# Second attention of a two-layer adaLN block: softmax sums through a ones column, products turned back and divided with queries on partitions

## The chip, the cores and the metric

The kernel runs on the eight cores of one Trainium2 chip, each with one sequence of 256 tokens by 128 channels, with the same weights and the same program and no exchange between them. The metric is the device time of the slowest core in microseconds; less is better.

## The reference

Per core, two layers. Everything up to the second attention (layer norm, attention with 16 heads of 64, a mixture of 8 experts) is as before and isn't touched. What matters here:

```python
h = layernorm(x) * (1 + ca) + sa
# second attention: 16 heads of 8, in 4 groups that share keys and values, 256 tokens
Xr = rope(h); Q, K, V = Xr @ W_q.T, Xr @ W_k.T, Xr @ W_v.T
scores = einsum('bghsd,bgtd->bghst', Q, K) / sqrt(8) + triu(ones, 1) * -1e9
out = einsum('bghst,bgtd->bghsd', softmax(scores), V)
x = x + ga * (out.reshape(b, s, 128) @ W_o.T)
h = layernorm(x) * (1 + cb) + sb
# then 4 layers of: top 2 of 4 experts, each layernorm -> 128x512 -> gelu -> 512x128
x = x + gb * experts(h)
```

## The kernel before

Tokens are treated in two halves of 128, called h = 0 and 1 (a token sees only keys at or before it, so half 0 has 128 keys, half 1 has 256). Each engine runs a queue of its own, written out by hand in `build`; semaphores order them among each other. The order of the lines in each engine's function is the order in which the work runs.

The second attention is the class `Attention1`. Its scores stand with queries on partitions. A batch is one PSUM bank of them: four heads of 128 keys in half 0 (4 batches), two heads of 256 keys in half 1 (8 batches). For one batch (h, n):

- TensorE, `pe_scores` (L1001): the products of queries and keys, into one of two banks.
- VectorE, `dve_mask` (L1014, L1015): adds the mask, scales, finds the row minimum, and writes to one of two buffers.
- ScalarE, `act_exps` (L1025): the exponential, with the row sum as accumulated output.
- VectorE, `dve_normalise` (L1049, L1041): the reciprocal of the sums and the multiplication of the probabilities, head by head; GpSimd, `pool_normalise`, takes some of the heads (L1041).
- TensorE, `pe_turn` (L1068): four transposes, so that keys stand on partitions. ScalarE, `act_turned` (L1075), copies the result out; VectorE does so for the last batch (L1082).
- TensorE, `pe_heads` (L1099), once for two batches: values times probabilities, channels on partitions, in one bank for the half.

After the last pair of a half the bank is copied (`act_heads` L1107, `dve_heads` L1112), four accumulated matmuls (`pe_out`, L1117; eight passes, since an fp32 matmul runs in two) multiply by W_o, which is laid out with zeros between the groups, and `dve_x` (L1123) adds the gated result to x. Then the second experts begin (`Experts1`): `pe_enter` (L1211) turns x so that tokens stand on partitions, `dve_enter_stats` (L1136 to L1140), a power on GpSimd (L1144) and `dve_enter` (L1148, L1223, L1225) normalise and modulate it; then the first layer's own norm with `pe_turn` (L1246), `pe_logits` (L1269), the router on VectorE (L1279 to L1285, L243 to L254, later L271 to L289), and the experts themselves: `pe_up` (L1298), gelu on ScalarE (L1308), `pe_down` (L1324), `dve_bias` (L1340) and `dve_weigh` (L1352).

Half 0's first batches run inside the loop of the first experts for half 1 (units u = 0 to 11: `e0.pe_up` L821, ScalarE L830, VectorE L838 and L842, `e0.pe_down` L853); the scores stand at units 5, 7, 8 and 10, the exponentials behind, the transposes four units behind the scores. Then comes the norm of half 1, and then the eight batches of half 1, into which half 0's output, its entry to the experts and the first item of the experts (item 0 is half 0 of the first layer, expert units g = 0 to 3) are woven. `keep_warm` (L138) puts matmuls on zeros into TensorE's queue, two per batch; they compute nothing. Behind half 1's last batch the queue holds `pe_up(1)`, `pe_out(1)`, `pe_up(2)`, `pe_enter(1)`, `pe_down(0)`, `pe_up(3)`, `pe_down(1)`, `pe_down(2)`.

## Time and profile before

| | before |
|---|---|
| median of 3 runs, us | 239.15 (238.16 to 241.88) |
| profiled execution, us | 240.63 |
| its span on the slowest core, us | 238.8 |
| TensorE busy, matmuls | 220.7 us, 92% |
| VectorE busy | 164.6 us, 69% |
| ScalarE busy | 113.3 us, 47% |
| GpSimd busy | 73.3 us, 31% |

In the page and the trace PE is TensorE, DVE is VectorE, ACT is ScalarE, POOL is GpSimd. The profile is one execution; its own time is that of its slowest core with what lies around the span. The second attention of half 1 lies between 148 and 171 us of the span. A row of the timeline has start, duration, engine, line, operation, output and input with their sizes, the count of instructions merged, and in brackets how long the engine idled before it and what released it. Matmuls are pipelined, so a row's duration runs on into the next row. The granted clock is the share of full speed that TensorE was given: 1.00 is 2.4 GHz, 0.50 is 1.2 GHz.

### The profile page before, as it was taken

To read this page: it belongs to the slowest core of one execution; us is meant where nothing else is said; L and a number is where in the kernel's file an instruction comes from. 1 tells how busy PE (TensorE), PEld (TensorE's weight loads), DVE (VectorE), ACT (ScalarE), POOL (GpSimd) and SP (SyncE) were. 2 spreads that over 40 slices of the span, in tenths; PEclk is the share of its full clock that TensorE was granted. 3 is DMA by queue.
4 is the path that set the end of the run, shared out by engine and by line. 5 is a ranking of instruction groups with operands and counts; after the bars stand their busy time and mean duration, and the time that the engine had idled before them with its cause. 6 is when DMAs were issued, how large, how long until landed. Compare 5 with 4: busy or idle time off the path is not lost.

```text
span 238.8 us, 5323 instructions; the slowest of 8 cores (235.9 to 238.8 us)
## 1 busy us (share of the span) xinstructions
PE 220.7 (92%) x1873; PEld 193.6 (81%) x1873; DVE 164.6 (69%) x649; ACT 113.3 (47%) x319; POOL 73.3 (31%) x115
## 2 busy tenths in 40 slices
PE   8998988897989977999999999979879999999995
PEld 7987946564877566999999977858769999999994
DVE  2387576459746699467886875977368776668874
ACT  6522233349514671212134753857534655555662
POOL 4578333003320624003000330244015424523540
PEclk9999999999999999999999999997999988899998
DMA  7879999400700089994000031000000000000000
GB/s 153 166 195 199 202 244 371 188 0 8 275 0 1 3 291 305 299 338 178 0 4 0 4 108 67 4 0 0 3 0 1 3 1 3 0 4 0 0 14 11
DMA packets 8361, 21.75 MB, mean 91 GB/s; under 512 B 1712, under 2 KB 6064, under 8 KB 7568
## 3 DMA queue, kind: packets, MB, share of 16 engines
q1 hardware_dynamic: 7616, 20.50, 29.3%
q10 hardware_dynamic: 720, 0.92, 1.7%
q8 instruction: 15, 0.25, 0.4%
q14 instruction: 10, 0.08, 0.1%
HBM read 18.41 MB, written 0.13 MB: 78 GB/s over the span
## 4 chain that ended last, share of the span: by engine, by line
PE 74%; DVE 15%; issue 4%; ACT 4%; POOL 2%; DVEq 0%
PE bank L1298 12%; PE bank L1324 12%; PE bank L821 8%; PE bank L592 7%; PE bank L608 4%; PE bank L138 4%; PE bank L853 3%; PE bank L454 3%; PE bank L499 3%; PE bank L727 2%; PE bank L564 2%; PE bank L1099 2%; DVE logits_probs L1015 2%; PE bank L1068 2%; PE bank L741 2%
## 5 line engine op out<-in xcount | busy, mean ns | idle before, releaser
L1308 ACT ACTIVATE scores<-bank,pars 128x128 f32<-128x128 f32 x128 | 36.4, 370 | 30.2 <-PE bank L1298 30.2
L1324 PE MATMUL bank<-e_w,scores 128*128 128x128 f32 x256 | 35.5, 285 | 1.8 <-DVE scores L1352 1.5
L1298 PE MATMUL bank<-scores,e_w 128*128 128x128 f32 x256 | 35.7, 285 | 0.0
L1324 PEld LDWEIGHTS bank<-e_w,scores 128*128 128x128 f32 x256 | 32.6, 200 | 2.4 <-issue 1.8
L1298 PEld LDWEIGHTS bank<-scores,e_w 128*128 128x128 f32 x256 | 32.3, 199 | 0.2 <-issue 0.2
L821 PE MATMUL bank<-qk,e_w 128*128 128x128 f32 (+1 forms) x192 | 26.0, 278 | 0.0
L821 PEld LDWEIGHTS bank<-qk,e_w 128*128 128x128 f32 (+1 forms) x192 | 22.9, 182 | 0.7 <-issue 0.3
L592 PE MATMUL bank<-e_w,mlp_w 128*128 128x256 f32 (+4 forms) x88 | 20.7, 357 | 2.9 <-DVE e_w L579 1.5
L830 ACT ACTIVATE rope_parts<-bank 128x256 f32<-128x256 f32 (+1 forms) x24 | 9.1, 379 | 26.9 <-PE bank L821 22.2
L574 ACT ACTIVATE e_w<-bank 64x256 f32<-64x256 f32 (+4 forms) x22 | 7.4, 337 | 28.2 <-PE bank L564 28.2
L592 PEld LDWEIGHTS bank<-e_w,mlp_w 128*128 128x128 f32 x88 | 14.1, 189 | 8.0 <-ACT e_w L574 5.4
L1025 ACT ACTIVATE logits_probs<-logits_probs 128x128 f32<-128x128 f32 (+1 forms) x32 | 14.2, 445 | 5.9 <-DVE logits_probs L1015 5.9
L1252 POOL TENSOR_SCALAR scores<-scores,pars 128x128 f32<-128x128 f32 x24 | 10.9, 459 | 19.8 <-DVE scores L1259 19.8
L138 PE MATMUL bank<-spare 128*128 128x128 f32 x80 | 15.9, 343 | 1.0 <-DVE spare L1640 1.0
L662 POOL TENSOR_TENSOR logits_probs<-logits_probs,inv_row_sum 128x256 f32<-128x256 f32 (+5 forms) x8 | 7.9, 993 | 26.7 <-DVE inv_row_sum L669 26.7
L1041 POOL TENSOR_SCALAR logits_probs<-logits_probs 128x128 f32<-128x128 f32 (+1 forms) x9 | 7.1, 794 | 28.7 <-DVE logits_probs L1049 28.7
L1352 DVE SCALAR_TENSOR_TENSOR scores<-bank,r_comb,scores 128x128 f32<-128x128 f32 x30 | 10.4, 347 | 7.6 <-PE bank L1324 7.0
L579 DVE COPY e_w<-bank 64x256 f32<-64x256 f32 (+4 forms) x22 | 8.3, 379 | 10.0 <-PE bank L564 9.7
L138 PEld LDWEIGHTS bank<-spare 128*128 128x128 f32 x80 | 13.6, 245 | 1.9 <-DVE spare L1640 1.0
L600 ACT ACTIVATE hidden<-bank,cols 128x512 f32<-128x512 f32 (+4 forms) x22 | 13.1, 595 | 1.4 <-PE bank L592 1.4
L608 PE MATMUL bank<-hidden,mlp_w 128*64 128x256 f32 (+4 forms) x88 | 12.6, 366 | 0.8 <-ACT hidden L600 0.8
L467 DVE TENSOR_TENSOR e_w<-bank,rope 128x1024 f32<-128x1024 f32 x8 | 9.8, 1224 | 4.8 <-PE bank L454 4.7
(177 smaller groups left out, 446.7 us busy)
## 6 DMA issues: line engine op xcount, KB each, us to landing
e_w<-in_e_w SPq DMA_DIRECT2D x4, 2048.0 KB, 19.4
e_w<-in_e_w SPq DMA_DIRECT2D x4, 960.0 KB, 12.3
e_w<-kerple_shifted SPq DMA_DIRECT2D x2, 1024.0 KB, 11.6
a_w<-in_a_w SPq DMA_DIRECT2D x1, 1041.0 KB, 7.8
e_w<-in_w_qk SPq DMA_DIRECT2D x4, 256.0 KB, 7.5
e_w<-in_b_rows SPq DMA_DIRECT2D x1, 1024.0 KB, 6.0
e_w<-kerple_shifted SPq DMA_DIRECT2D x2, 256.0 KB, 4.0
w_v_o<-in_w_v SPq DMA_DIRECT2D x1, 512.0 KB, 15.5
```

Source lines behind the costliest of these rows:

```text
L138: pe.matmul((k.spare_ps if bank is None else bank)[:, 0:P], k.spare, k.spare, start=True, stop=True)
L467: dve.tensor_tensor(self.parts[:, g % 2], places, tables, ALU.mult).then_inc(self.rope_parts, 1)
L592: mm = pe.matmul(side_by_side(self.hid_ps[n % 2][:, a * w:a * w + w], STEPS[n]), weights, step_columns(values, STEPS[n]), start=True, stop ...
L600: act.activation(self.hid[:, n % 2, 0:2 * w], self.hid_ps[n % 2][:, 0:2 * w], ACT.Gelu, bias=self.cols[:, 3:4])\
L608: mm = pe.matmul(self.step_ps(n)[64 * half:64 * half + 64, 0:w], self.w2, self.hid[:, n % 2, half * w:half * w + w], start=False, stop=Tru ...
L821: mm = pe.matmul(self.up_place(h, u)[:, j, a, :], self.w[:, e, c0:c0 + n], self.xe[:, e, :], start=True, stop=True)
L1025: op = act.activation(self.probs[:, at % self.SLOTS, cols], self.masked[:, at % self.MASKED, cols], ACT.Exp, scale=-1.0, bias=self.low[:, ...
L1252: return eng.tensor_scalar(self.xe[:, g % self.XS, :], src, self.par(l, e), self.par(l, E1 + e), ALU.mult, ALU.add)
L1298: mm = pe.matmul(self.h_ps[g % self.UPS][:, P * fc:P * fc + P], self.w[:, i // HALVES, e, P * fc:P * fc + P], self.xe[:, g % self.XS, :], ...
L1308: op = act.activation(self.hid[:, g % self.HS, fc, :], self.h_ps[g % self.UPS][:, P * fc:P * fc + P], ACT.Gelu, bias=self.par(i // HALVES, ...
L1324: mm = pe.matmul(self.y_ps[g % 2][:, 0:P], self.hid[:, g % self.HS, fc, :], self.w[:, i // HALVES, e, F1 + P * fc:F1 + P * fc + P], start= ...
L1352: dve.scalar_tensor_tensor(dst, y, comb, self.acc, ALU.mult, ALU.add).then_inc(self.tw_done, 1)
```

## The change

The values get a ninth column of ones (`pool_zero`), so that `pe_heads` gives each head's sum of unnormalised probabilities beside the product. The normalisation of the probabilities on VectorE and GpSimd and the accumulated output of the exponential are gone. After the last pair, the product is copied out, turned back with queries on partitions (`pe_back`), its sums inverted and the eight channels of each head multiplied (`dve_scaled`), packed to 128 channels, turned again (`pe_turn_o`), copied (`act_o`), and multiplied by W_o in one matmul (`pe_out`). Half 0 does this at batches 0 to 2 of half 1. Half 1 does it in two sides of two columns of heads each, which need two more banks; the first side is ready after six of its batches.

The queues are rewritten around it: the two early transposes of half 0 stand three units behind their scores, those of half 1 two batches behind and not three; three fillers a batch and not two; the entering multiplications of half 0 go to GpSimd (`enter`); statistics and apply of item 0 move to batches 6 and 7, the router behind the last masks; the first bias moves ahead of half 1's x, and `pe_down(0)` ahead of `pe_out(1)`.

```diff
     def pool_zero(self, pool, after):
         pool.memset(self.v, 0.0).then_inc(self.v_zeroed, 1)
+        pool.wait_ge(self.v_zeroed, 1)
+        pool.memset(self.v[:, :, :, D1:D1 + 1], 1.0).then_inc(self.v_zeroed, 1)
...
-                                bias=self.low[:, h, p:p + 1], accum_out=self.tot[:, h, p:p + 1])
+                                bias=self.low[:, h, p:p + 1])
...
     def pe_turn(self, pe, h, n):
         at = self.count(h, n)
-        pe.wait_ge(self.normed, at + 1)
-        if self.pool_heads(h, n):
-            pe.wait_ge(self.normed_pool, n + 1 if h == 0 else self.NB[0] + self.POOL_BATCHES.index(n))
+        pe.wait_ge(self.exp_done, at + 1)
...
+    def dve_unscaled(self, dve, h, side):
+        cols = self.side_columns(h, side)
+        dve.wait_ge(self.pv_done, self.pairs_until(h, side))
+        since(dve, self.back_done, h)
+        dve.tensor_copy(self.unscaled[:, cols], self.pv_ps[h][side][:, cols]).then_inc(self.unscaled_out, 1)
+    def pe_back(self, pe, h, side):
+        rs = self.SIDES[h][side]
+        pe.wait_ge(self.unscaled_out, h + side + 1)
+        for r in range(rs.start, rs.stop):
+            mm = pe.transpose(self.back_ps[h][side][:, P * r:P * r + P], self.unscaled[:, P * r:P * r + P], self.k.ident)
+        mm.then_inc(self.back_done, 1)
+    def dve_scaled(self, dve, h, side):
...
+        dve.wait_ge(self.back_done, h + side + 1)
+        dve.reciprocal(inv, back[:, :, :, D1]).then_inc(self.inverted, 1)
+        dve.wait_ge(self.inverted, h + side + 1)
+        since(dve, self.o_turned, h)
+        dve.tensor_tensor(o, back[:, :, :, 0:D1], inv.unsqueeze(3).broadcast_to([P, G1, rs.stop - rs.start, D1]), ALU.mult)           .then_inc(self.o_scaled, 1)
+    def pe_turn_o(self, pe, h):
+        pe.wait_ge(self.o_scaled, 2 * h + 1)
+        pe.transpose(self.o_ps[h], self.o.rearrange("p n d -> p (n d)"), self.k.ident).then_inc(self.o_turned, 1)
+    def act_o(self, act, h):
+        act.wait_ge(self.o_turned, h + 1)
...
+        act.activation(self.o_t, self.o_ps[h], ACT.Copy).then_inc(self.o_out, 1)
     def pe_out(self, pe, h):
         pe.wait_ge(self.o_out, h + 1)
-        for r in range(R1):
-            mm = pe.matmul(self.qo_ps[h][:, 0:P], self.w_o[:, r, :], self.o[:, P * r:P * r + P], start=(r == 0), stop=(r == R1 - 1))
-        mm.then_inc(self.wo_done, 1)
+        pe.matmul(self.qo_ps[h][:, 0:P], self.w_o, self.o_t, start=True, stop=True).then_inc(self.wo_done, 1)
...
-            if u - 4 in A1_SCORES:
-                a1.pe_turn(pe, 0, A1_SCORES.index(u - 4))
+            if u - 3 in A1_SCORES[:2]:
+                a1.pe_turn(pe, 0, A1_SCORES.index(u - 3))
...
-        for n in range(a1.NB[1] + 4):
+        for n in range(a1.NB[1] + 3):
...
+            if n < a1.NB[1]:
+                keep_warm(pe, k, 3, b[0] if n else b[5])
```

TensorE at the end of the loop of the first experts, of the kernel before: the last `pe_down` rows, and among them the second early transpose (L1068), behind the last `pe_up` (L821 with 96 rows):

```order
L853 MATMUL bank<-qk,e_w_last 128x128 x2
L1001 MATMUL bank<-a_k,a_q 128x128 x4
L821 MATMUL bank<-qk,e_w 96x128 x4
L853 MATMUL bank<-qk,e_w 128x128 x2
L1068 MATMUL bank<-cols,logits_probs 128x128 x4
```

The same place in the kernel of the change, whose transposes of probabilities are L1044 and whose scores are L1005:

```order
L853 MATMUL bank<-qk,e_w_last 128x128 x2
L1044 MATMUL bank<-cols,logits_probs 128x128 x4
L1005 MATMUL bank<-a_k,a_q 128x128 x4
L821 MATMUL bank<-qk,e_w 96x128 x4
L853 MATMUL bank<-qk,e_w 128x128 x4
```

The transpose has moved from behind the last `pe_up` to ahead of the scores in front of it.

TensorE behind half 1's last batch, before; L1099 is the last `pe_heads`, L1117 `pe_out`, L1211 `pe_enter`, L1298 and L1324 the experts' up and down:

```order
L1099 MATMUL bank<-qk,logits_probs 32x128 x8
L1298 MATMUL bank<-scores,e_w 128x128 x4
L1117 MATMUL bank<-logits_probs,a_w 128x128 x4
L1298 MATMUL bank<-scores,e_w 128x128 x4
L1211 MATMUL bank<-cols,x 128x128
L1324 MATMUL bank<-e_w,scores 128x128 x4
L1298 MATMUL bank<-scores,e_w 128x128 x4
L1324 MATMUL bank<-e_w,scores 128x128 x8
```

The same place in the change; L1077 is `pe_heads`, L1108 `pe_back`, L1123 `pe_turn_o`, L1132 `pe_out`, L1225 `pe_enter`, L1314 and L1340 up and down:

```order
L1077 MATMUL bank<-qk,logits_probs 32x128 x8
L1314 MATMUL bank<-scores,e_w 128x128 x4
L1108 MATMUL bank<-cols,logits_probs 128x128 x2
L1123 MATMUL bank<-cols,logits_probs 128x128
L1340 MATMUL bank<-e_w,scores 128x128 x4
L1132 MATMUL bank<-logits_probs,a_w 128x128
L1314 MATMUL bank<-scores,e_w 128x128 x4
L1225 MATMUL bank<-cols,x 128x128
L1314 MATMUL bank<-scores,e_w 128x128 x4
L1340 MATMUL bank<-e_w,scores 128x128 x8
```

`pe_back` and `pe_turn_o` have come in, `pe_out` is one matmul, and `pe_down(0)` stands ahead of it, so that one `pe_up` and one `pe_down` are left between `pe_enter` and `pe_down(2)`.

VectorE at the same time, in the change: copy of the first side (L1101), copy of the last turned batch, reciprocal and product (L1116, L1119), then the router, then the second side:

```order
L1101 COPY logits_probs<-bank 128x256
L1058 COPY qk<-bank 128x512
L1116 RECIPROCAL logits_probs<-bank 128x4x2
L1119 TENSOR_TENSOR logits_probs<-bank,logits_probs 128x4x16
L1295 TENSOR_TENSOR e_sigma<-token_plus_eps,token_rstd 128x1
L1297 SCALAR_TENSOR_TENSOR e_shift<-scores,token_mean_var,pars 128x4
L1301 SCALAR_TENSOR_TENSOR r_values<-bank,e_sigma,e_shift 128x4
L243 MAX r_best<-r_values 128x8
L248 COPY r_replaced<-r_best 128x2
L254 MATCH_REPLACE r_left<-r_replaced,r_values 128x16
L1101 COPY logits_probs<-bank 128x256
L1116 RECIPROCAL logits_probs<-bank 128x4x2
```

Before, that queue held the copy of the last turned batch and the copy of the whole bank (L1082, L1112) there, with the router ahead of both:

```order
L1285 SCALAR_TENSOR_TENSOR r_values<-bank,e_sigma,e_shift 128x4
L243 MAX r_best<-r_values 128x8
L248 COPY r_replaced<-r_best 128x2
L254 MATCH_REPLACE r_left<-r_replaced,r_values 128x16
L1049 RECIPROCAL logits_probs<-logits_probs 128x2
L1041 TENSOR_SCALAR logits_probs<-logits_probs 128x256 x2
L1049 RECIPROCAL logits_probs<-logits_probs 128x2
L1041 TENSOR_SCALAR logits_probs<-logits_probs 128x256 x2
L1082 COPY qk<-bank 128x512
L1112 COPY logits_probs<-bank 128x512
```

The router has moved behind the last masks, between the two sides of half 1's output.

## Rows read from the trace of the kernel before

**Rows 1.** The spans of the cores and their mean granted clock.
```profile
core 0: 236.0 us, clock 0.986
core 3: 238.8 us, clock 0.977
core 5: 238.0 us, clock 0.986
```
**Rows 2.** Windows: length, each engine's busy time, TensorE's granted clock, DMA.
```profile
core 3: us, PE busy (x) PEld busy (x) DVE busy (x) ACT busy (x) POOL busy (x), PEclk, DMA share, GB/s
148.00:158.00 10.00, 10.00 (x79) 8.01 (x77) 8.49 (x48) 6.86 (x24) 2.74 (x3) 1.00 0.01 2
160.20:163.80 3.60, 3.60 (x17) 3.42 (x18) 3.50 (x19) 2.54 (x9) 1.48 (x3) 0.53 0.00 0
169.00:182.00 13.00, 10.97 (x100) 10.38 (x100) 8.64 (x35) 4.59 (x17) 2.33 (x5) 1.00 0.00 1
191.00:208.00 17.00, 17.00 (x133) 17.00 (x132) 11.32 (x49) 8.73 (x32) 6.67 (x13) 0.83 0.00 1
...
core 0: us, PE busy (x) PEld busy (x) DVE busy (x) ACT busy (x) POOL busy (x), PEclk, DMA share, GB/s
163.80:169.00 5.20, 4.68 (x40) 3.74 (x36) 0.68 (x2) 3.60 (x8) 0.00 (x0) 0.81 0.00 0
```
**Rows 3.** TensorE's timeline on core 3.
```profile
137.34 0.60 PE L1068 MATMUL bank<-cols,logits_probs 128*128 128x128 f32 x4
...
148.32 0.51 PE L1001 MATMUL bank<-a_k,a_q 24*128 24x256 f32 x4
...
153.47 0.60 PE L1068 MATMUL bank<-cols,logits_probs 128*128 128x128 f32 x4
154.00 0.50 PE L1001 MATMUL bank<-a_k,a_q 24*128 24x256 f32 x2
154.43 0.71 PE L138 MATMUL bank<-spare 128*128 128x128 f32 x4
...
157.01 1.07 PE L1099 MATMUL bank<-qk,logits_probs 128*32 128x128 f32 x16
...
160.16 0.45 PE L1246 MATMUL bank<-cols,scores 128*128 128x128 f32 x1 [1.65 <-DVE scores L1148]
...
171.56 1.06 PE L1117 MATMUL bank<-logits_probs,a_w 128*128 128x128 f32 x8
...
173.35 0.27 PE L1211 MATMUL bank<-cols,x 128*128 128x128 f32 x1
...
177.76 1.13 PE L1324 MATMUL bank<-e_w,scores 128*128 128x128 f32 x8 [1.47 <-DVE scores L1352]
```
**Rows 4.** TensorE's timeline on core 5.
```profile
148.31 0.51 PE L1001 MATMUL bank<-a_k,a_q 24*128 24x256 f32 x4
...
179.57 1.13 PE L1324 MATMUL bank<-e_w,scores 128*128 128x128 f32 x8 [1.47 <-DVE scores L1352]
```
**Rows 5.** TensorE's timeline on core 0.
```profile
146.06 0.50 PE L1001 MATMUL bank<-a_k,a_q 24*128 24x256 f32 x4
...
177.55 1.13 PE L1324 MATMUL bank<-e_w,scores 128*128 128x128 f32 x8 [1.46 <-DVE scores L1352]
```
**Rows 6.** Groups by line and shape, 139 to 182 us: count, busy, mean ns, idle.
```profile
L1025 ACT ACTIVATE logits_probs<-logits_probs 128x256 f32<-128x256 f32 x16 | 8.0, 500 | 4.3 <-DVE logits_probs L1015 4.3
L1015 DVE CUSTOM_DVE_ANT_0 logits_probs<-bank,a_w 128x256 f32<-128x256 f32 x16 | 6.1, 420 | 1.2 <-issue 1.2
L1025 ACT ACTIVATION_READ_ACCUMULATOR logits_probs<-logits_probs 128x1 f32 x20 | 3.7, 186 | 0.0
L1041 POOL TENSOR_SCALAR logits_probs<-logits_probs 128x256 f32<-128x256 f32 x3 | 3.3, 1085 | 11.3 <-DVE logits_probs L1049 11.3
```
**Rows 7.** VectorE's timeline on core 3.
```profile
163.40 0.24 DVE L1279 TENSOR_TENSOR e_sigma<-token_plus_eps,token_rstd 128x1 f32<-128x1 f32 x1
...
164.62 0.16 DVE L254 MATCH_REPLACE8 r_left<-r_replaced,r_values 128x16 f32<-128x16 f32 x1
...
176.81 0.35 DVE L1340 SCALAR_TENSOR_TENSOR scores<-e_w,r_comb,scores 128x128 f32<-128x128 f32 x1
177.27 0.35 DVE L1352 SCALAR_TENSOR_TENSOR scores<-bank,r_comb,scores 128x128 f32<-128x128 f32 x1
```

More of the change, by code:

```diff
@@ L880, in __init__ @@
         self.turned = k.qk_place[:, 0:self.TURNED * BANK].rearrange("p (n t) -> p n t", n=self.TURNED)
-        self.low, self.tot, self.inv, self.wait_cell = (later.take([P, HALVES, H1]) for _ in range(4))
-        self.o = later.take([P, BANK])
+        self.low, self.wait_cell = (later.take([P, HALVES, H1]) for _ in range(2))
+        self.inv = later.take([P, HALVES, G1, R1])
+        self.unscaled, self.o, self.o_t = later.take([P, BANK]), later.take([P, H1, D1]), later.take([P, P])
         b = k.bank
@@ L1089, in pe_heads @@
             pe.wait_ge(self.q_ready, self.PARTS * (h + 1))
+        if h == 1 and n == 3:
+            pe.wait_ge(self.o_scaled, 1)
         if first + 2 == sum(self.NB):
@@ new lines, in side_columns, with pairs_until, act_unscaled @@
+    def side_columns(self, h, side):
+        rs = self.SIDES[h][side]
+        return slice(P * rs.start, P * rs.stop)
+    def pairs_until(self, h, side):
+        return self.NB[0] // 2 if h == 0 else (self.NB[0] + self.NB[1]) // 2 - 1 + side
+    def act_unscaled(self, act, h, side):
+        cols = self.side_columns(h, side)
+        act.wait_ge(self.pv_done, self.pairs_until(h, side))
+        act.activation(self.unscaled[:, cols], self.pv_ps[h][side][:, cols], ACT.Copy).then_inc(self.unscaled_out, 1)
@@ L1545, in _ @@
         a1.pool_zero(pool, (a0.turn_done, len(a0.TURNS)))
-        for n in range(a1.NB[0] - 1):
-            a1.pool_normalise(pool, 0, n)
         norms[1].pool_root(pool, AT_A1)
-        a1.pool_normalise(pool, 1, 0)
         e1.norm.pool_root(pool, e1.enter_turn(0), 0)
-        a1.pool_normalise(pool, 1, 2)
-        a1.pool_normalise(pool, 1, 3)
+        e1.enter(pool, 0)
         e1.norm.pool_root(pool, e1.item_turn(0), 0)
@@ L1626, in _ @@
         a1.act_round(act, 1)
[L1627 to L1628 removed]
+        a1.act_unscaled(act, 0, 0)
+        for n in range(a1.NB[1] + 1):
             if n < a1.NB[1]:
                 a1.act_exps(act, 1, n)
[L1631 removed]
+            if n == 1:
+                a1.act_o(act, 0)
+            if n == a1.NB[1]:
                 setup.act_table(act, ACT.Gelu)
[L1633 to L1635 removed]
+            if n >= 2:
+                a1.act_turned(act, 1, n - 2)
+        e1.act_gelu(act, 0)
+        a1.act_o(act, 1)
+        for g in range(1, NG):
             e1.act_gelu(act, g)
@@ L1790, in _ @@
         a1.dve_split(dve, 1)
-        for n in range(a1.NB[1] + 2):
-            if n < a1.NB[1]:
-                a1.dve_mask(dve, 1, n)
-            if n >= 2:
-                a1.dve_normalise(dve, 1, n - 2)
-            if n == 1:
+        for n in range(a1.NB[1]):
+            a1.dve_mask(dve, 1, n)
+            if n == 0:
+                a1.dve_scaled(dve, 0, 0)
+            if n == 2:
                 a1.dve_x(dve, 0)
@@ L2017, in _ @@
         a1.pe_scores(pe, 1, 0)
-        for n in range(a1.NB[1] + 4):
+        for n in range(a1.NB[1] + 3):
             if n + 1 < a1.NB[1]:
                 a1.pe_scores(pe, 1, n + 1)
+            if n < a1.NB[1]:
+                keep_warm(pe, k, 3, b[0] if n else b[5])
             if n == 0:
+                a1.pe_back(pe, 0, 0)
+            if n == 1:
+                a1.pe_turn_o(pe, 0)
+            if n == 2:
                 a1.pe_out(pe, 0)
-            if n == 2:
+            if n == 3:
                 e1.pe_enter(pe, a1, 0)
-            if n == 6:
+            if n == a1.NB[1]:
                 e1.pe_turn(pe, 0)
-            if n == 7:
-                e1.pe_logits(pe, 0)
-            if n < a1.NB[1]:
-                keep_warm(pe, k, 2)
-            if 0 <= n - 3 < a1.NB[1]:
-                a1.pe_turn(pe, 1, n - 3)
-            if n == a1.NB[1]:
-                e1.pe_up(pe, 0)
-            if n >= 5 and n % 2 == 1:
-                a1.pe_heads(pe, 1, n - 4)
-            if n == a1.NB[1] + 3:
-                e1.pe_up(pe, 1)
+            if 0 <= n - 2 < a1.NB[1]:
+                a1.pe_turn(pe, 1, n - 2)
+            if n == a1.NB[1] + 1:
+                e1.pe_up(pe, 0)
+                pe.wait_ge(e1.x_kept, 1)
+                a1.pe_back(pe, 1, 0)
+                e1.pe_logits(pe, 0)
+            if n >= 4 and n % 2 == 0:
+                a1.pe_heads(pe, 1, n - 3)
+        e1.pe_up(pe, 1)
+        a1.pe_back(pe, 1, 1)
+        a1.pe_turn_o(pe, 1)
+        e1.pe_down(pe, 0)
         a1.pe_out(pe, 1)
@@ L2043, in _ @@
         e1.pe_enter(pe, a1, 1)
-        e1.pe_down(pe, 0)
         e1.pe_up(pe, 3)
```

124 lines of the change are left out of this document (48 added, 76 removed).

## Prediction

> **What bounds the kernel now.** I read five views in this order. First the spans of the cores: the slowest, core 3, takes 238.8 us and the page's execution as a whole 240.63 us, so 1.8 us lie around the span [rows 1]. Core 5 takes 238.0 us, core 0 236.0 us. The reader is to see that the slowest core is not slow for the same reason in each case. Core 3 ran its experts from 191 to 208 us at a granted clock of 0.83 [rows 2]; core 5 has a mean clock as high as core 0's, and is late by 2.26 us already at the first scores of half 1 of the second attention (148.31 against 146.06, L1001), which it keeps to the end [rows 4, 5].
>
> Then the chain that ended last, which from the second attention on stays on TensorE for most of its length. Behind 178 us only the second experts' matmuls are left, in the same number and order before and after. So an edit of the second attention is worth what it moves the last point at which TensorE waits there: `pe_down(2)` (L1324), which starts at 177.76 us on core 3, waits for VectorE's L1352, and is called Z here; the first scores of half 1 (L1001, 148.32) are called S [rows 3]. S to Z takes 29.44 us on core 3, 31.26 on core 5 and 31.49 on core 0 [rows 3 to 5]. The cores run one program, so the difference of 2 us is clock.
>
> Then TensorE's timeline in that stretch: it waits 1.65 us before L1246, the experts' `pe_turn(0)`, and 1.47 before Z [rows 3]. Then the windows: from 148 to 158 TensorE is busy without a gap at a granted clock of 1.00, the 2.4 GHz level; right behind the 1.7 us wait the rows show 0.53 from 160.2 to 163.8, nearly all of it the 1.2 GHz level, and core 0 still shows 0.81 over 163.8 to 169 [rows 2].
>
> **The change, part by part.**
>
> *End of the loop of the first experts.* The second of the two early transposes of half 0 stood behind the last `pe_up` and stands ahead of it now. A row of TensorE runs on into the next one by some 0.1 to 0.17 us (153.47 + 0.60 against 154.00), so this one takes 0.43 of its 0.60 us [rows 3]. Behind that `pe_up` hang ScalarE's tanh, VectorE's gate, the last mask, and x, for which the norm of half 1 waits. TensorE has no wait in that loop, so the total of its work up to there is the same but this chain starts 0.43 later: +0.4 us. The divisions taken from VectorE and GpSimd there ran beside TensorE: nothing. Nothing else between x and S changes on the chain: 148.32 becomes 148.75.
>
> *Softmax.* Per batch VectorE loses a reciprocal and one or two multiplies, GpSimd nine multiplies in all, ScalarE the read of the accumulator (0.186 us behind each exponential, half of it hidden), so two heads take 0.8 us on ScalarE for 1.0 [rows 6]. VectorE is left with two masks a batch (0.42 each, 0.7 to 0.8 us a batch) [rows 6] and the small chain of half 0. Before, that queue held the 1.7 us wait; now TensorE's own queue is longer than either.
>
> *TensorE's queue.* In rows, scores of a batch take 0.43, two fillers 0.54 of their 0.71, a transpose of four 0.53 where scores follow, a pair of `pe_heads` 1.0 of its 1.07 [rows 3]. There are three fillers now: 0.76. `pe_out` drops from eight passes (171.56, 0.89 of its 1.06) to two, 0.11; `pe_back` adds 0.44 and 0.22, `pe_turn_o` 0.11 twice. The sum of TensorE's work from S to Z grows by 8 x 0.22 (fillers) + 0.66 + 0.22 - 2 x 0.78 = 1.1 us. I then walked the new order through with the waits beside it (times as if S stayed at 148.32; the 0.4 comes last). Scores of batch 2 start at 150.1, of 3 at 151.5, 4 at 153.3, 5 at 155.2, 6 at 157.8, 7 at 159.5; transposes 5 at 162.8 and 7 at 165.1, `pe_up(0)` 165.5, the last heads 166.8 to 167.8. The masks on VectorE, with its own waits for `pe_back`, for the output matmul and for the entering transpose (about 0.6, 1.0 and 0.9 us), end at 149.6, 151.4, 152.1, 154.1, 156.3, 157.6, 159.3 and 161.0. Scores n needs mask n-2: batch 3 has its mask just in time (151.4 for 151.5), the others have 1 us or more to spare. The two entering multiplies that go to GpSimd (0.5 us each, if a 128-column one is half of the 1.085 of 256 columns [rows 6]) are ready at 158.0, before VectorE gets to the statistics on them at 159.2. The experts' first transpose comes at 163.2 and its input is ready at 161.2. So the 1.7 us wait goes, and only some 0.1 to 0.3 at transpose 5's copy stays.
>
> *The tail.* `pe_up(1)` ends at 168.7. `pe_back(1, 1)` waits for VectorE's copy, which stands behind the whole router chain (seven small instructions, 163.40 to 164.78, 1.35 us) [rows 7] and so ends at 169.0: a wait of 0.45. `pe_turn_o` then waits for reciprocal and product: 0.8. Then `pe_down(0)`, out, `pe_up(2)` and `pe_enter(1)` at 172.1. From `pe_enter` (173.35 before) to Z (177.76) runs a chain over VectorE and GpSimd of 4.41 us, out of which one step leaves, the bias (L1340, 176.81 to 177.27): 3.95 [rows 3, 7]. Only `pe_up(3)` and `pe_down(1)` lie beside it now (1.8 us with the enter, where `pe_down(0)` made it 2.8), so the wait at Z grows from 1.5 to about 2.1 us. Z starts at 172.1 + 3.95 = 176.05, and S to Z takes 27.7 us.
>
> *The sum.* On core 3: 29.44 - 27.7 - 0.4 = 1.3 us less, 240.63 to 239.3. On core 5: 31.26 - 27.7 - 0.4 = 3.1 less; on core 0 3.3 less. The new walk has no low clock in it, and that is where the 2 us between the cores come from. The three runs of before have their median 1.5 us under the profiled execution, at a span of about 237.4 us, which an execution without the 0.83 stretch gives (core 5 has 238.0, core 0 236.0); there the saving is core 5's or core 0's. So 239.15 - 3.2 = 236.0 us if TensorE keeps its clock behind Z.
>
> *Whether it does.* Cores 3 and 0 lost it about the wait of 1.7 us [rows 2], and the stretch that holds the 1.5 us before Z and the matmuls behind it has 1.00 throughout [rows 2]. The new wait at Z, 2.1 us, with 1.25 us in two pieces shortly ahead, is longer than both. What it costs if the clock falls: before, 160.2 to 163.8 holds 3.6 us at the low level and the same work takes half of that at the high one, 1.7 to 1.8 us [rows 2]. Behind Z all work is TensorE's, so it is paid in full. The Trainium skill, TensorE: Matmul & The Clock Gate, section The HAM clock gate, says that the slow clock is the default and that TensorE's own recent activity is what releases it; by that rule the fillers guard the batches, and a longer wait further back gives the gain away again. The trace agrees at 160 us (0.53 behind the wait); it has no wait of 2.1 us between dense matmuls. I take it that the clock falls once: 239.15 - 3.2 + 1.75 = 237.7 us.
>
> **The rivals.**
> A, the forecast: the batches go without a wait, the clock falls once behind Z. 237.7 us, own range 236.8 to 238.8. Chance 0.5.
> B, the clock holds behind Z: 236.0 us. For it: at Z the neighbours are full 128-column matmuls, and 1.5 us did nothing there; against it, the length. Chance 0.25.
> C, the gain is lost in the batches: VectorE has three new waits in its queue ahead of masks, and batch 3 has no slack. If each costs TensorE what VectorE waits (2.5 us), S to Z is 30.2 and the old low stretch likely comes back with it: between 238.5 and 240 us, no change. It decides where VectorE falls over 1 us behind my walk. Chance 0.18.
> D, slower: the clock falls at the two waits around 169 us too, and stays low for two stretches behind Z, as on core 0. That costs three stretches, 5.2 us, against 3.2 gained: 241.2 us. It decides if the two waits at 169 come to more than 1.7 us together. Chance 0.07.
> That the change does nothing but add work (fillers, `pe_back`) would be C.
>
> **How the numbers follow.** The bounds: if no wait and no low clock is left on core 5 and Z's wait is 1.5 as before, 235.4; with C in full 240. A stretch at 0.83 like core 3's on the slowest core leaves only 1.3 of the 3.1 and costs about 1.8 against the point. The range 235.4 to 239.8 takes in A, B and most of C, and leaves out D and C's upper end, under 0.2. Faster by over 2% (about what a measurement of this kernel can tell from no change) needs under 234.4 us, more than B gives: 0.07. Slower by over 2% needs over 243.9, more than D: 0.04, for an execution in which D meets the 0.83 stretch. The rest 0.89.
>
> **What would show it.** In the profile of the changed kernel: x of the first experts 0.4 us later against its loop (the last `pe_up` behind the transpose); no wait of TensorE over 0.5 us between the first scores of half 1 and `pe_up(0)`, and granted clock 1.00 there; two waits of 0.4 to 0.9 us at `pe_back(1, 1)` and `pe_turn_o(1)`; one of about 2 us before `pe_down(2)`, and a low granted clock behind it on most cores; S to Z 27.7 us plus what the clock takes. Waits of VectorE over 1.5 us ahead of a mask, or TensorE waiting at `pe_scores`, would prove C; a clock of 1.00 behind Z would prove B. I am wrong altogether if VectorE's chain from `pe_enter` to Z isn't about 4 us.

## The result and the profile after

| | before | after |
|---|---|---|
| median, us | 239.8 (20 runs) | 238.23 (237.43 to 240.67, 20 runs) |
| ratio to before, 95% interval | | 0.9952 (0.9933 to 0.9971) |
| profiled execution, us | 240.63 | 240.51 |
| its span on the slowest core, us | 238.8 | 238.7 |
| span, median over all cores and runs, us | 236.2 | 235.15 |
| span of a run's slowest core, median, us | 238.0 | 236.45 |
| TensorE busy | 220.7 (92%) | 219.5 (92%) |
| VectorE busy | 164.6 (69%) | 158.0 (66%) |
| ScalarE busy | 113.3 (47%) | 110.6 (46%) |
| GpSimd busy | 73.3 (31%) | 67.1 (28%) |

The change makes the kernel half a per cent faster: the interval of the ratio lies below 1, but the change is within 2%. The two rows of spans have, for the kernel before, the runs that stood beside the experiments. The three runs that stood beside the kernel had their median at 239.15, the twenty taken with the change at 239.8, so the predicted saving of 1.45 us is met by one of 1.2 (the ratio) to 1.6 us (the medians).

First the cores of the profiled execution of after (span, mean granted clock), which answer to [rows 1]:
```profile
core 0: 234.6 us, clock 0.992
core 1: 235.6 us, clock 0.999
core 2: 235.3 us, clock 0.991
core 3: 235.1 us, clock 0.992
core 4: 238.7 us, clock 0.992
core 5: 235.6 us, clock 1.000
core 6: 236.0 us, clock 0.999
core 7: 234.3 us, clock 0.991
```
Seven cores end 2.7 to 4.4 us before core 4. What they do between S (now L1005) and Z (now L1340) is in TensorE's timeline, here core 0's; the wait of 1.65 us of [rows 3] is gone:
```profile
147.78 0.51 PE L1005 MATMUL bank<-a_k,a_q 24*128 24x256 f32 x4
...
163.15 0.27 PE L1262 MATMUL bank<-cols,scores 128*128 128x128 f32 x1
...
168.87 0.44 PE L1108 MATMUL bank<-cols,logits_probs 128*128 128x128 f32 x2
169.87 0.33 PE L1123 MATMUL bank<-cols,logits_probs 128*128 128x128 f32 x1 [0.56 <-DVE logits_probs L1119]
...
172.04 0.27 PE L1225 MATMUL bank<-cols,x 128*128 128x128 f32 x1
...
175.92 1.13 PE L1340 MATMUL bank<-e_w,scores 128*128 128x128 f32 x8 [1.82 <-DVE scores L1368]
176.89 0.27 PE L1262 MATMUL bank<-cols,scores 128*128 128x128 f32 x1
177.56 1.13 PE L1340 MATMUL bank<-e_w,scores 128*128 128x128 f32 x8 [0.40 <-DVE scores L1368]
```
S to Z takes 28.14 us on core 0 and 28.14 to 28.16 on every other core, where before it took 29.44 to 31.7. All batches run without a wait. Two waits are left, 0.56 us at `pe_turn_o(1)` and 1.82 at Z; one of 0.40 right behind Z, at `pe_down(3)`, is new. A part of what sets core 4 apart is in the windows on three cores (length, busy times, granted clock, DMA):
```profile
core 3: us, PE busy (x) PEld busy (x) DVE busy (x) ACT busy (x) POOL busy (x), PEclk, DMA share, GB/s
160.00:170.00 10.00, 9.30 (x101) 8.12 (x97) 4.90 (x21) 5.92 (x16) 2.65 (x5) 1.00 0.01 2
178.20:182.00 3.80, 3.46 (x23) 3.27 (x22) 3.05 (x15) 1.70 (x7) 2.83 (x5) 0.76 0.00 0
...
core 0: us, PE busy (x) PEld busy (x) DVE busy (x) ACT busy (x) POOL busy (x), PEclk, DMA share, GB/s
179.40:183.00 3.60, 3.26 (x29) 3.07 (x28) 3.20 (x15) 2.18 (x8) 2.83 (x5) 1.00 0.00 0
...
core 4: us, PE busy (x) PEld busy (x) DVE busy (x) ACT busy (x) POOL busy (x), PEclk, DMA share, GB/s
178.50:181.90 3.40, 3.00 (x20) 2.79 (x20) 2.48 (x10) 0.00 (x0) 0.65 (x2) 0.80 0.00 0
181.90:185.00 3.10, 2.97 (x17) 2.78 (x17) 2.56 (x14) 1.06 (x5) 2.35 (x5) 0.67 0.00 0
```
Behind Z the clock falls on cores 2, 3 and 4 and holds on the other five. Z to the end is 58.71 us on core 0 (234.63 less 175.92) and 60.38 on core 3 (235.13 less 174.75): such a stretch costs 1.66 us. Core 4 pays it and reaches S only at 150.31, where the other cores reach it at 146.60 to 149.17. Two things ahead of the changed code make it so late.

The first shows at the first projections of the program, on core 0 before, and below it on core 5 before (TensorE's timeline):
```profile
8.21 2.05 PE L454 MATMUL bank<-h,e_w 128*128 128x128 f32 x16
```
```profile
9.69 4.49 PE L454 MATMUL bank<-h,e_w 128*128 128x128 f32 x20
```
On one core 16 matmuls take 2.05 us, on the other 20 take 4.49, 1.75 times as long for each. I take it that core 5 is still at the 1.2 GHz level. Its own windows do not say so, they show a granted clock of 1.00 there; the ground is core 2 of before, whose matmuls are as slow, and whose windows show the low level (its window from 8 to 10 us, then its timeline):
```profile
8.00:10.00 2.00, 2.00 (x11) 2.00 (x11) 0.86 (x5) 1.60 (x3) 1.38 (x1) 0.50 0.87 243
```
```profile
8.35 4.52 PE L454 MATMUL bank<-h,e_w 128*128 128x128 f32 x24
```
Before, cores 3 and 5 are late by 2.2 us at S for this, cores 2 and 7 by 0.9 to 1.1 us. Which cores it meets differs from execution to execution, before and after. In the changed kernel's profile it meets cores 1, 4, 5 and 6 in full.

The second is a halt of TensorE at 43 us, for which the profile shows nothing that it waited for ("issue"; core 4 of after, TensorE's timeline):
```profile
43.01 1.72 PE L499 MATMUL bank<-qk 32*128 32x128 f32 x50 [1.44 <-issue]
```
Halts of 0.34 to 1.73 us at this line, between 39.8 and 43.0 us, stand in 9 of the 112 core traces of all kernels here. One is in the kernel before with the swap shown below, whose code up to S is that of before, so they do not come from the change; their cause stays open. A run's time is that of its slowest core: in 11 of the 14 profiled executions that core reached S at 148.3 us or later, and it pays what it loses behind Z on top.

### The profile page after: what moved, and what is told of

The parts are those of the page before. It is cut to its first block, busy times and chain, and to the rows that moved or that the text cites. A ratio compares the mean times of both kernels' runs of the same rounds, so it can differ in the third digit from the quotient of the medians.

```text
span 238.7 us, 5289 instructions; the slowest of 8 cores (234.3 to 238.7 us)
## 1 busy us (share of the span) xinstructions
PE 219.5 (92%) x1887; PEld 192.2 (81%) x1887; DVE 158.0 (66%) x619; ACT 110.6 (46%) x289; POOL 67.1 (28%) x109
## 4 chain that ended last, share of the span: by engine, by line
PE 80%; DVE 11%; ACT 3%; issue 3%; POOL 1%; DVEq 0%
PE bank L1314 12%; PE bank L1340 12%; PE bank L821 8%; PE bank L592 7%; PE bank L138 6%; PE bank L608 4%; PE bank L853 4%; PE bank L454 3%; PE bank L499 3%; PE bank L1077 3%; PE bank L1005 2%; PE bank L727 2%; PE bank L564 2%; PE bank L1044 2%; PE bank L741 2%
## 5 line engine op out<-in xcount | busy, mean ns | idle before, releaser
L1324 ACT ACTIVATE scores<-bank,pars 128x128 f32<-128x128 f32 x128 | 36.4, 370 | 27.5 <-PE bank L1314 27.5
L1340 PE MATMUL bank<-e_w,scores 128*128 128x128 f32 x256 | 34.4, 279 | 2.5 <-DVE scores L1368 2.2
L1314 PE MATMUL bank<-scores,e_w 128*128 128x128 f32 x256 | 35.3, 283 | 0.0
L1340 PEld LDWEIGHTS bank<-e_w,scores 128*128 128x128 f32 x256 | 31.5, 194 | 3.1 <-issue 2.6
L1314 PEld LDWEIGHTS bank<-scores,e_w 128*128 128x128 f32 x256 | 32.1, 197 | 0.2 <-issue 0.2
L821 PE MATMUL bank<-qk,e_w 128*128 128x128 f32 (+1 forms) x192 | 26.0, 278 | 0.0
L821 PEld LDWEIGHTS bank<-qk,e_w 128*128 128x128 f32 (+1 forms) x192 | 22.9, 182 | 0.7 <-issue 0.3
L138 PE MATMUL bank<-spare 128*128 128x128 f32 x96 | 17.1, 322 | 1.0 <-DVE spare L1656 1.0
L186 POOL TENSOR_TENSOR rstd<-var_plus_eps,neg_half 128x1 f32<-128x1 f32 x6 | 3.3, 551 | 47.8 <-DVE var_plus_eps L182 47.8
L1268 POOL TENSOR_SCALAR scores<-scores,pars 128x128 f32<-128x128 f32 x24 | 10.8, 456 | 21.0 <-DVE scores L1275 21.0
L138 PEld LDWEIGHTS bank<-spare 128*128 128x128 f32 x96 | 14.3, 223 | 2.5 <-DVE spare L1656 1.0
L1368 DVE SCALAR_TENSOR_TENSOR scores<-bank,r_comb,scores 128x128 f32<-128x128 f32 x30 | 10.5, 349 | 6.3 <-PE bank L1340 5.9
L1029 ACT ACTIVATE logits_probs<-logits_probs 128x128 f32<-128x128 f32 (+1 forms) x32 | 12.3, 445 | 4.5 <-DVE logits_probs L1019 4.4
L838 DVE SCALAR_TENSOR_TENSOR rope_parts<-rope_parts,bank 128x256 f32<-128x256 f32 (+1 forms) x24 | 9.9, 414 | 4.9 <-ACT rope_parts L830 4.9
```

What stands on the lines that cost most here:

```text
L138: pe.matmul((k.spare_ps if bank is None else bank)[:, 0:P], k.spare, k.spare, start=True, stop=True)
L821: mm = pe.matmul(self.up_place(h, u)[:, j, a, :], self.w[:, e, c0:c0 + n], self.xe[:, e, :], start=True, stop=True)
L838: dve.scalar_tensor_tensor(self.linear[0:n, at % 2], self.tanh[0:n, at % 2], 1.0, a[:, :, 0, :], ALU.add, ALU.mult)\
L1029: op = act.activation(self.probs[:, at % self.SLOTS, cols], self.masked[:, at % self.MASKED, cols], ACT.Exp, scale=-1.0, bias=self.low[:, ...
L1268: return eng.tensor_scalar(self.xe[:, g % self.XS, :], src, self.par(l, e), self.par(l, E1 + e), ALU.mult, ALU.add)
L1314: mm = pe.matmul(self.h_ps[g % self.UPS][:, P * fc:P * fc + P], self.w[:, i // HALVES, e, P * fc:P * fc + P], self.xe[:, g % self.XS, :], ...
```

## The experiments

Below, "span" is the median over all cores and runs of a kernel; that of the kernel before, run beside each, is 236.2 to 236.3. It moves with what an edit does to every core; the time moves with the worst of eight.

**After again**, no edit.

> The changed kernel again, as the comparison for the other kernels of this call on one chip. Both theories expect what was measured: about 1.5 us under the kernel before in the median, S to Z (from the first scores of half 1 to pe_down(2)) 28.1 us where the clock holds, a wait of 1.8 us before Z, and a low granted clock behind Z on some of the eight cores and not on the others.

238.53 us (12 runs), ratio 0.9959 (0.9929 to 0.9988), span 235.6. S to Z 28.14 to 28.16 on every core; the clock fell behind Z on two of eight. Two cores had the halt at L499, 1.16 and 1.73 us, and one of them was the slowest. The result stands.

**The kernel before with fillers in the place of its wait.**
```diff
             if n == 6:
+                keep_warm(pe, k, 7)
                 e1.pe_turn(pe, 0)
```

> The kernel before with seven fillers (matmuls on zeros, about 1.5 us) in TensorE's queue ahead of the experts' pe_turn(0), where it waits 1.65 us. Nothing else is changed. Theory 1 (most of what the change gave is the clock that no longer falls behind that wait): the wait stays filled, the granted clock stays 1.00 on all cores, S to Z falls from 29.4 to 31.5 us to about 27.8, and the median falls by 1.7 to 3.4 us, as much as the change gave or more. Theory 2 (the gain is the work taken off VectorE and GpSimd and the shorter output matmul): no gain, within 0.5 us of before, since fillers add no useful work.

237.73 us, ratio 0.9933 (0.9907 to 0.996), span 234.5. Seven matmul pairs that compute nothing take the place of the wait and make the kernel faster. TensorE's timeline on core 5, from S to Z, without a wait at L1246 now:
```profile
148.30 0.50 PE L1001 MATMUL bank<-a_k,a_q 24*128 24x256 f32 x4
...
160.15 0.33 PE L1246 MATMUL bank<-cols,scores 128*128 128x128 f32 x1
...
177.03 1.13 PE L1324 MATMUL bank<-e_w,scores 128*128 128x128 f32 x8 [1.47 <-DVE scores L1352]
```
S to Z is 28.72 to 28.74 us on all cores, with no low clock in it. So the 2 us between the cores of before, and on every core 0.7 to 2.9 us of its S to Z (29.44 to 31.7), were clock.

**The kernel before with one swap on GpSimd.**
```diff
         a1.pool_normalise(pool, 1, 2)
-        a1.pool_normalise(pool, 1, 3)
         e1.norm.pool_root(pool, e1.item_turn(0), 0)
+        a1.pool_normalise(pool, 1, 3)
```

> The kernel before with one step moved on GpSimd: the power for the experts' first norm (L1144) ahead of the last multiply of the second attention there (L1041, 1.1 us), which stood in front of it. Theory 1a (the 1.65 us wait is GpSimd's queue order): the root comes 1.0 us earlier, the wait falls to about 0.6 us, the clock then holds on most cores, and the median falls by 1 to 3 us. Theory 2 (the wait is the divisions on VectorE as a whole): VectorE is busy with its next mask and multiplies anyway, the wait falls by less than 0.3 us and the time stays.

236.89 us, ratio 0.9917 (0.9882 to 0.9951), span 233.5. TensorE's timeline on core 0:
```profile
157.69 0.33 PE L1246 MATMUL bank<-cols,scores 128*128 128x128 f32 x1 [0.40 <-DVE scores L1148]
159.64 0.39 PE L1269 MATMUL bank<-pars,scores 128*128 128x4 f32 x2 [0.73 <-DVE scores L1259]
166.38 1.07 PE L1099 MATMUL bank<-qk,logits_probs 128*32 128x128 f32 x16 [0.88 <-DVE qk L1082]
174.58 1.13 PE L1324 MATMUL bank<-e_w,scores 128*128 128x128 f32 x8 [1.47 <-DVE scores L1352]
```
The wait of 1.65 us is 0.40, the clock holds on every core, and S (147.10) to Z takes 27.48 us: less than after's 28.14. The long wait hung on one GpSimd multiply of 1.09 us [rows 6] ahead of a root. This swap brings as much as the whole change: beside it, the changed kernel had 238.53 us and a span of 235.6.

**After with fillers at Z.**
```diff
         e1.pe_down(pe, 1)
+        keep_warm(pe, k, 8, b[0])
         e1.pe_down(pe, 2)
```

> The changed kernel with eight fillers (about 1.7 us) in TensorE's queue ahead of pe_down(2), where it waits 1.8 us. Theory 1 (behind Z the clock falls on some cores and costs each of them 1.7 us): S to Z stays 28.1 to 28.3, the low clock behind Z disappears on all cores, the median falls by 0.3 to 1 us against the changed kernel, since the slowest core is often one of those that had it. Rival (what is late at the end is only the start of the kernel on that core): the median stays within 0.2 us.

237.76 us, ratio 0.9935 (0.9904 to 0.9966), span 234.7. No core has a wait at Z or a low clock behind it, and Z comes no later: it starts 28.16 us after S on core 6, as in the changed kernel. Beside it the changed kernel had 238.53 us and a span of 235.6, so the gain is 0.8 us by these medians and 0.9 by the span, as the first theory had it; the intervals of the two ratios overlap. It is not 1.7 us, since late starters remain and only two or three cores in eight had anything to win.

**After with two fillers a batch.**
```diff
-                keep_warm(pe, k, 3, b[0] if n else b[5])
+                keep_warm(pe, k, 2, b[0] if n else b[5])
```

> The kernel after with two fillers a batch in half 1 instead of three, seven batches and the first, nothing else. A filler takes 0.22 us of TensorE's queue. Theory 1 (between S and Z TensorE's own queue is the pace, VectorE's masks have room): up to the first wait that isn't TensorE's, 8 x 0.22 = 1.8 us go, of which 0.3 to 0.8 come back as waits for masks (batch 3 has the least room), so S to Z falls from 28.15 to between 26.4 and 27.2 us, and the time by about 1.2 us, to about 237 us. Theory 2 (VectorE's masks are the pace already and the fillers stand where TensorE would wait): S to Z stays at 28.1, and waits of 0.2 us or more stand ahead of most scores. Theory 3 (the fillers guard the clock): waits over 1.5 us come up in the batches, a low granted clock stands behind them, and S to Z is 28.5 or more.

```profile
151.67 0.50 PE L1005 MATMUL bank<-a_k,a_q 24*128 24x256 f32 x2 [0.19 <-DVE logits_probs L1019]
```
S to Z is 26.81 us, 1.34 less, and this is the one wait that comes up (TensorE's timeline, core 0, at the scores of batch 3, the batch that the walk had called just in time). TensorE's queue is the pace, and a filler is worth (1.34 + 0.19) / 8 = 0.19 us. The span falls by 2.0 us to 233.15. The time doesn't follow as far as these runs can tell: 238.19 us (8 runs), ratio 0.9911 (0.9868 to 0.9954), runs from 235.65 to 239.02, where the two kernels below that differ from after by little had 238.38 and 238.26 beside it. Three of eight cores lost the clock behind Z, among them a late starter (core 5: span 235.9 beside core 2's 232.1).

**After with `pe_down(0)` nearer to Z.**
```diff
-        e1.pe_down(pe, 0)
-        a1.pe_out(pe, 1)
         e1.pe_up(pe, 2)
+        a1.pe_out(pe, 1)
         e1.pe_enter(pe, a1, 1)
+        e1.pe_down(pe, 0)
```

> The kernel after with pe_down(0) put behind pe_enter(1) (pe_up(2), pe_out(1), pe_enter(1), pe_down(0), pe_up(3), pe_down(1), Z), so that the chain from the entering of half 1 starts earlier and more work of TensorE lies beside it. Theory: Z starts about 0.4 us earlier against S, its wait falls from 1.83 to about 1.1 us, no low granted clock is left behind Z on any core, and the time falls by 0.4 us, and by up to 1.7 more on the core that had the low stretch: median 237.2 to 237.9 us. Rival: the wait only moves (to pe_out(1), which now has pe_up(2) alone between it and the product's copy), is over 1.5 us there, and the low clock follows it: no gain, 238.2 to 238.6.

TensorE's timeline, core 0:
```profile
168.75 0.33 PE L1123 MATMUL bank<-cols,logits_probs 128*128 128x128 f32 x1 [0.56 <-DVE logits_probs L1119]
170.65 0.33 PE L1225 MATMUL bank<-cols,x 128*128 128x128 f32 x1 [0.45 <-DVE x L1137]
174.59 1.13 PE L1340 MATMUL bank<-e_w,scores 128*128 128x128 f32 x8 [0.93 <-DVE scores L1368]
```
S to Z is 27.92 us, only 0.23 shorter, since 0.45 of the wait went to the entering; but the wait at Z is 0.93, and the clock held behind it on all eight cores. 237.5 us, ratio 0.9894 (0.9879 to 0.991), span 234.3. Its four runs lie between 237.25 and 237.62. That the clock behind Z made the spread of the other times is not shown by it: with fillers at Z the clock held too in the profiled execution, and those times went from 237.42 to 239.13.

**After with the early transposes put back,** and ScalarE's copies of them likewise.
```diff
-            if u - 3 in A1_SCORES[:2]:
-                a1.pe_turn(pe, 0, A1_SCORES.index(u - 3))
+            if u - 4 in A1_SCORES:
+                a1.pe_turn(pe, 0, A1_SCORES.index(u - 4))
```

> The kernel after with the two early transposes of half 0 put back to their place behind the last pe_up of the first experts' loop, on TensorE and ScalarE (as before the change). The first term of my sum says +0.4 us for the new place: so S comes 0.4 us earlier, VectorE's wait at L842 and pe_down's wait there (0.48) go or shrink, S to Z stays at 28.15, and the time falls by 0.4. Rival: the norm of half 1 waits for something else, S stays where it is (S less L164 at 8.72 us), and the time stays within 0.1 us.

TensorE's timeline on core 0, before, after and of this kernel, from a matmul 31 us ahead of S that the edit doesn't touch:
```profile
114.53 0.46 PE L164 MATMUL bank<-x,mean_mat 128*128 128x128 f32 x2
...
146.06 0.50 PE L1001 MATMUL bank<-a_k,a_q 24*128 24x256 f32 x4
```
```profile
115.85 0.46 PE L164 MATMUL bank<-x,mean_mat 128*128 128x128 f32 x2
...
137.91 0.71 PE L853 MATMUL bank<-qk,e_w_last 96*128 96x128 f32 x4 [0.48 <-DVE qk L842]
...
147.78 0.51 PE L1005 MATMUL bank<-a_k,a_q 24*128 24x256 f32 x4
```
```profile
116.79 0.46 PE L164 MATMUL bank<-x,mean_mat 128*128 128x128 f32 x2
...
148.28 0.51 PE L1005 MATMUL bank<-a_k,a_q 24*128 24x256 f32 x4
```
31.53, 31.93 and 31.49 us, and within 0.02 of that on every core of the three: the new place costs 0.4, and putting them back returns it; TensorE then no longer waits 0.48 for L842. 238.38 us, ratio 0.9935 (0.9906 to 0.9963), is not to be told from after's 238.23: the step is shown by the trace alone.

**After with a load on VectorE.**
```diff
             a1.dve_mask(dve, 1, n)
+            if n >= 2:
+                for i in range(2 * n, 2 * n + 2):
+                    dve.tensor_scalar(k.e0_place.a[:, 2048 + 256 * i:2304 + 256 * i], k.parts_place[:, 0:2 * P], 1.0, None, ALU.mult)
```

> The kernel after with two idle multiplies on VectorE (128 rows, 256 columns, about 0.3 us each by the masks of 256x2 at 0.42) behind each mask of half 1 from batch 2 on, 12 in all, 0.6 us a batch; their results are used by nothing. Theory 1 (VectorE has 1 us or more to spare at the masks, as the walk says, save at batch 3): the first one or two batches cost nothing, then each further one costs TensorE what VectorE is late: S to Z grows by 1.5 to 3 us, with waits ahead of scores from batch 5 on, and the clock falls if one is over 1.6 us. Theory 2 (VectorE catches up in its own waits of 0.5 to 1.0 us for pe_back, for pe_out and for the entering, which the load fills first): S to Z grows by less than 1 us.

The group of the load (147 to 166 us, core 0):
```profile
L1807 DVE TENSOR_SCALAR e_w<-rope_parts 128x256 f32<-128x256 f32 x12 | 3.1, 302 | 0.0
```
3.1 us more on VectorE and nothing on TensorE: S to Z 28.14 to 28.16 on all cores, the same two waits, 238.26 us, ratio 0.9949 (0.9913 to 0.9986). My expectation of 1.5 to 3 us was wrong. VectorE had spare time in each batch, and it still waited 2.2 us for TensorE at L1268 behind the last mask. Rival C is dead. At three fillers a batch TensorE gains nothing here from the first 3.1 us that VectorE is spared; no run put a load on GpSimd.

**All three edits together**, two fillers, `pe_down(0)` moved, transposes back.

> The kernel after with the three edits of the last runs together: two fillers a batch instead of three, pe_down(0) behind pe_enter(1), and the early transposes back behind the last pe_up. If they add up: S to Z 28.15 - 1.34 (fillers) - 0.23 (pe_down(0)) = 26.6 us, no low granted clock behind Z since the wait there is about 0.93 us, S 0.4 us earlier from the first experts on; cores with an early start at about 231.5 us of span, those with a late start at 233.7, and the time about 235.6 us. Rival: the clock falls elsewhere, now that TensorE has fewer fillers (for instance at the 0.6 us in the tail): a low stretch somewhere between S and 185 us on several cores, and 236.5 to 237.5.

235.98 us (5 runs), ratio 0.988 (0.983 to 0.993), span 232.5. S to Z is 26.59 us on every core, the clock holds behind Z on every core, early starters end at 231.3 to 232.4 and late ones at 233.2 to 234.0: the three edits add up.

**The same with one filler, and with none.**

> As the run with the three edits together, with one filler a batch. If TensorE's queue is still the pace, 8 x 0.19 = 1.5 us less; but with two fillers one wait for a mask of 0.19 us has come up already, so the larger part should come back as waits for masks and copies: S to Z 25.9 to 26.5 us, waits of 0.1 to 0.5 us each at several batches, time within 0.7 us of the run with two fillers. Rival: the low clock comes up in the batches, S to Z over 27.5 us.

> As the run with the three edits together, with no filler in the batches of half 1. Theory (VectorE's and ScalarE's chain of a batch is the pace from here on): S to Z no shorter than with one filler (25.8 to 26.3 us) if the clock stays, as the waits take the fillers' place. Since no single wait comes near 1.6 us, I expect no low clock. Rival (what guards the clock is the fillers' work and not the shortness of a wait): a low granted clock between S and S + 20 us on most cores, S to Z 27.5 us or more, time at or above 237.5 us.

With one: 240.5 us, ratio 1.0069 (1.0026 to 1.0113), slower than before. Two of its cores in windows:
```profile
core 1: us, PE busy (x) PEld busy (x) DVE busy (x) ACT busy (x) POOL busy (x), PEclk, DMA share, GB/s
146.20:149.40 3.20, 2.86 (x18) 1.99 (x19) 2.67 (x17) 1.52 (x4) 0.00 (x0) 1.00 0.00 0
150.00:160.00 10.00, 9.86 (x90) 7.85 (x92) 6.64 (x37) 8.52 (x19) 2.23 (x5) 1.00 0.01 2
...
core 6: us, PE busy (x) PEld busy (x) DVE busy (x) ACT busy (x) POOL busy (x), PEclk, DMA share, GB/s
146.20:149.40 3.20, 2.85 (x19) 1.96 (x18) 2.52 (x16) 1.47 (x5) 0.00 (x0) 1.00 0.00 0
150.00:160.00 10.00, 9.95 (x45) 7.73 (x46) 4.55 (x27) 5.09 (x12) 1.46 (x3) 0.50 0.01 2
158.00:167.00 9.00, 9.00 (x47) 6.97 (x43) 2.69 (x16) 3.34 (x7) 0.55 (x1) 0.51 0.00 0
```
Core 1 keeps the clock, has S to Z in 25.24 us and the shortest span of all profiled cores, 230.1 us. Core 6 does half the matmuls in the same window at half the clock, needs 32.59 us and ends at 237.5. From S to 149.4 us the two cores do the same, 2.86 and 2.85 us of 3.20 busy at a clock of 1.00. Five of the eight cores went core 6's way, and the only wait of 0.1 us or more between S and the fall on core 6 was this one (its TensorE timeline):
```profile
148.95 0.50 PE L1005 MATMUL bank<-a_k,a_q 24*128 24x256 f32 x2 [0.33 <-DVE logits_probs L1019]
...
150.06 0.80 PE L1132 MATMUL bank<-logits_probs,a_w 128*128 128x128 f32 x2
```
With none all eight cores lost the clock (core 2's windows):
```profile
150.00:160.00 10.00, 9.91 (x44) 7.13 (x45) 5.14 (x31) 5.97 (x14) 1.90 (x4) 0.50 0.01 2
158.00:167.00 9.00, 8.86 (x68) 6.98 (x67) 4.07 (x18) 5.44 (x11) 1.86 (x4) 0.70 0.00 0
```
238.31 us, ratio 0.997 (0.993 to 1.001): no difference from before. With no fillers to do at half speed, its S to Z with the low clock is 28.25 to 29.75 us, where the kernel with one needs up to 32.59. For both the rival was right: the fillers guard the clock in the batches, though no wait there came near 1.6 us. The longest waits in the batches grow a little as fillers go (0.19, 0.33 and 0.61 us), so these runs alone do not part the amount of TensorE's work from the length of the waits; but the kernel before with the swap waits 0.40 and 0.73 us with two fillers a batch, and its clock fell there on one core in sixteen. The Trainium skill, TensorE: Matmul & The Clock Gate, section The HAM clock gate, has the slow clock as the default that recent activity releases; these three kernels agree, with two, one and no filler a batch and the clock lost on none, five and eight of eight cores.

**The swap again, beside the three edits.**

> The kernel before with GpSimd's root for the first experts' transpose ahead of its last multiply, as in the earlier run of this kernel (236.89 us, S to Z 27.48), beside the three edits together on one chip. Theory: 236.9 again, 1.3 us or so above the run with the three edits, so that most of what the change can bring (S to Z 31.4 to 26.6 us) is the clock that the one swap saves, and 0.9 us of it is left for the restructured attention. Rival: the two are within 0.3 us of each other.

236.53 us, ratio 0.9903 (0.987 to 0.9935), span 233.55. The three edits are 1.05 us ahead by the span and 0.55 by the time, and the two intervals of the ratio overlap. By the traces, S to Z is 0.89 us shorter with the three edits (26.59 for 27.48) and Z to the end 0.3 longer (58.7 for 58.4), which leaves 0.6; the rest of the span's 1.05 is where S happened to lie. One core of eight fell to the low clock behind the 0.4 and 0.7 us waits that the swap leaves (core 2, windows; its S to Z 29.06 for 27.48):
```profile
157.00:161.00 4.00, 3.27 (x23) 2.68 (x24) 3.76 (x22) 3.31 (x11) 1.57 (x4) 0.79 0.00 0
```

## Why the prediction came out as it did

**What was right, and its size.** The 1.65 us wait went, and the low clock behind it with it: the 2 us between the cores were clock, as the fillers in the kernel before show without any other part of the change. The new place of the transpose costs 0.4 us, as the kernel with them put back shows. TensorE's queue is the pace of the batches (two fillers: 1.34 us shorter; 3.1 us on VectorE: nothing). Enter to Z takes 3.88 us for 3.95, the wait at Z 1.82 for 2.1. A low stretch costs 1.66 us for 1.75. Nothing came of rivals C and D.

**The step mis-sized: TensorE's queue.** The prediction added 1.1 us of work from S to Z. Measured without waits, the kernel before has 24.00 us there (27.48 less 0.40, 0.73, 0.88 and 1.47, in the run with the swap) and after has 25.76 (28.14 less 0.56 and 1.82): 1.75 us. The fillers are not the reason; they were counted at 0.22 and are worth 0.19. I had counted `pe_back` twice where it comes three times (168.87 above is the third), and at 0.66 in all where the three take 0.53, 0.43 and 0.44; that is 0.74 us more, and `pe_turn_o`, at 0.24 instead of 0.11 where scores follow it, adds to it; the eight fillers that were added stand against it with 0.2, being 0.03 us shorter each than I had them. This came back in part, as TensorE reached the tail later and found its copies ready: the 0.45 us at `pe_back(1, 1)` didn't come and the one behind it was 0.56 for 0.8. So S to Z was 28.14 and not 27.7.

**Missed: the wait behind Z.** `pe_down(3)` now waits 0.40 us for L1368. I had stopped the walk at Z, as if all behind it were the same; Z to the end is 58.71 us on a core whose clock holds, 58.43 before, so 0.3 us of the gain is lost there.

**The step that failed: the clock at Z and what the median is of.** The forecast is rival B's 236.0 us plus one low stretch of 1.75 us behind Z. Both terms missed, and their errors cancelled. The fillers at Z kept the clock on all eight cores, which is B's condition, and gave 237.76 us and not 236.0. And against that the low stretch cost 0.5 to 0.8 us in the median and not 1.75 (238.23, or 238.53 beside it), because it falls on one to three cores of eight, 11 of 40 in the five profiled kernels with the 1.8 us wait, and not on most. I priced a saving on one core, "the" slowest; the time is the maximum over eight cores of a start that is up to 2 us late (sometimes with the halt at L499 on top), S to Z, and the low stretch. A late core with its clock held ends at 235.6 and 1.8, 237.4 us, and one without at 237.3 and 1.8, 239.1; the median of 238.23 lies between them. That the forecast of 237.7 us came so near is luck in that part.

**Where B's 236.0 us went.** S to Z is 0.44 us longer than forecast and Z to the end 0.3. The twenty runs put before at 239.8 and not 239.15. The saving of 3.2 us was that of cores 0 and 5 of before; a core that was late there and lost less clock, as core 3 with its S to Z of 29.44 us, gains only 1.3. The prediction also read core 5's mean clock, as high as core 0's, without looking at its start, where its first matmuls took 1.75 times as long as core 0's; the low level there does not show in its granted clock.

**The ground for the clock.** I argued by the length of the wait. 1.46 us at Z before never cost the clock, in the 32 cores of the four profiled kernels with that wait; 1.82 does on about a quarter of 40, and that fits; but in the lighter work of the batches the kernel with one filler lost it on five of eight with no wait over 0.33 us. Length alone is not what decides.

**What the change is worth by itself.** The swap on GpSimd reached 236.5 to 236.9 us, under the changed kernel's 238.2. The restructured attention has no gain on top of it as it stands: its third filler (1.34 us), the earlier transposes (0.4) and the `pe_down(0)` too far ahead of Z (0.23, and the clock) take back more than it brings. With these three undone it has the lowest median here, 235.98 us, about 0.6 us under the swap by the traces; the times do not part the two.

## What to carry to other kernels

Take a wait of TensorE at two prices: its length, and the half speed of what follows, which here was as much again (1.65 us of wait, 0.7 to 2.9 us of clock). Look first for the one instruction that is late; a swap in another engine's queue brought no less than the rewriting. Fillers pay only in the number that just keeps the clock: with two a batch each was a cost of 0.19 us, with one the kernel was 4.5 us slower (240.5 against 235.98). And where several cores run one program, work out the time of the worst of them, with each core's chance of a late start and of a low stretch, not of a typical one.
